# The closing stage's first batch computed inside the last attention step

## The chip, the cores and the metric

The kernel runs on one core of a Trainium2 chip. The metric is device time in microseconds (us) of one execution; several executions of each kernel are timed, and one more is recorded by the hardware profiler. Smaller is better.

## The reference

Eight batches of 512 tokens with 256 channels (`x`) and, for each, a context of 1601 rows of 128 channels. In float32:

```python
xn = layernorm(x)
q, k, v    = heads(xn @ Wq + bq), heads(xn @ Wk + bk), heads(xn @ Wv + bv)       # 16 heads of 16
y  = softmax(causal(q k^T / 4)) v
qc, kc, vc = heads(xn @ Wcq + bcq), heads(ctx @ Wck + bck), heads(ctx @ Wcv + bcv)
y  = y + softmax(qc kc^T / 4) vc
x2 = x + (y @ Wp + bp)
xn = layernorm(x2)
c  = in_c
for t in range(8):                         # a recurrence over the batch axis
    f, i = sigmoid(xn[t] @ wf.T + c @ uf.T + bf), sigmoid(xn[t] @ wi.T + c @ ui.T + bi)
    g    = tanh(xn[t] @ wc.T + c @ uc.T + bc)
    c    = f * c + i * g
out = x2 + tanh(xn @ wo.T + c @ uo.T + bo)
```

## The kernel before, in words

Five engines run in parallel, each through its own instruction stream in order, and meet at semaphores. There is no planner at run time; the order on each engine is that of the program. Three stages follow each other.

**Stage A** normalises `x`, projects it and the context, and writes queries, keys and values to memory.

**Stage B, attention.** 32 steps: eight batches `b` times four groups `g` of four heads (`batch_b` on every engine). A step goes through 17 tiles of keys, four of the batch's own 512 tokens (cut to the causal part) and 13 of the context. For tile t TensorE computes four scores (`scores`, L905, one PSUM bank per head, banks 0 to 3), ScalarE exponentiates each (`exp_tile`, L744) and so frees its bank, and TensorE multiplies the result with the values into bank 4 (`products`, L926). TensorE's order inside the loop over t is: the four scores of tile t+1, then the products of tile t-1. Between them, in every step but the last, it puts the scores from which VectorE takes the row maxima for the following step (`misc`, L943 to L960, banks 5 to 7). After the self tiles and after the context tiles ScalarE copies bank 4 to `o_sb` (`copy_output`, L762), VectorE turns it (`turn`, L1195) and inverts the sums (`invert`, L1200), GpSimd scales (`scale`, L614) and adds both halves (`add_outputs`, L620), VectorE turns it back (`back`, L1209), and SyncE moves it by four transfers into `y_all` (`move_y`, L453). The second half of these pieces for a step s runs within step s+1, in places given by `OUTPUT_PIECES`. In the last step (b=7, g=3) VectorE has no row maxima to take.

**Stage C, closing.** Eight turns, one per batch. A turn's matmuls on TensorE: 24 of the gates from the normalised rows (`gates_x`, L1045, banks 0 to 5, from the transposed rows `xt2`), 16 with `wo` and 16 that project the next batch's attention output with `Wp` (`tokens_by`, L1024, banks 6 and 7), 24 of the gates from the state `ct` (`gates_c`, L1054), and eight transposes of the next batch's normalised rows `xh` (`x_transposes`, L1014). VectorE makes the residual `x2` of the next batch from the projection and `xb` (`residual`, L1308), its statistics (L1314, L1319), the normalised rows (`normalise`, L1328) and the state. GpSimd makes the factors of the normalisation (`norm_factors`, L546 to L554), keeps `x2` in `x2_all` (L655) and adds the bias row to the loaded input (`add_bias`, `xb` from `xc`, L641). ScalarE copies `xt2` out of PSUM (`evac_xt`, L797), copies the next batch's `y_all` to `yt` (`copy_y`, L792) and applies the gates' tanh (L810). SyncE loads the inputs of batches 1 to 7 into `xc` (L508).

**The seam.** After the last products TensorE projects batch 0 from `y_all` (L1060 to L1063), waits until all of `y_all` has landed (`wait_phase_b`), and transposes the normalised rows of batch 0. VectorE, ScalarE, GpSimd and SyncE also pass `wait_phase_b` before any work of stage C; VectorE then fills `half_cols` and `ct` (L1280, L1283) and makes the residual and normalised rows of batch 0 (L1349 to L1352). The buffers of stage C lie over those of stage B. The weights `wffn` and the input of batch 0, `xc`, are loaded in step g=1 of the last batch, into the place of the buffers of step g=0.

Of the kernel before, what the change touches and what calls it, by code (L numbers as in the profile page):

```python
# [28 lines left out]
B, T, C = 8, 512, 256  # L29
# [3 lines left out]
P = 128  # L33
EPS = 1e-5
MASKED = -1e30
NQ = T // P
# [32 lines left out]
def block_kernel(nc, x, ctx_t, w_proj, w_ctx, w_p, w_ffn, b_cols, b_rows, out):  # L69
# [8 lines left out]
    with es:  # L78
# [55 lines left out]

        with ExitStack() as sd:
            wffn = sb(sd, "wffn", [P, 8, NC, C])
            xc = sb(sd, "xc", [P, NQ, C])
            xb = sb(sd, "xb", [P, NQ, C])
            hx_all = sb(sd, "hx_all", [P, B, NQ, C])
            x2_all = sb(sd, "x2_all", [P, B, NQ, C])  # L140
            x2 = sb(sd, "x2", [P, NQ, C])
            yt = sb(sd, "yt", [P, NC, T])
            xh = sb(sd, "xh", [P, NQ, C])
            xt2 = sb(sd, "xt2", [P, NC, T])
            statc = sb(sd, "statc", [P, NQ, 6])
            mvc = sb(sd, "mvc", [P, NQ, 2])
            lntc = sb(sd, "lntc", [P, 4, NQ])
            gate = [sb(sd, f"gate{i}", [P, NC, T]) for i in range(3)]
            ig = sb(sd, "ig", [P, NC, T])
            fc = sb(sd, "fc", [P, NC, T])  # L150
            ct = sb(sd, "ct", [P, NC, T])
            ct_half = sb(sd, "ct_half", [P, NC, T])
            cu = sb(sd, "cu", [P, NQ, C])
            NF = 4
            fin = [sb(sd, f"fin{i}", [P, NQ, C]) for i in range(NF)]
# [158 lines left out]
        PLACES = G + 1  # L314

# [204 lines left out]
        def _(pool):  # L520
# [102 lines left out]
            def batch_b(b, first):  # L623
                for g in range(HG):
                    s = b * HG + g
                    cut_probs(b, g)
                    if not (first and g == 0):
                        add_outputs(s - 1)
                    scale(0, s)

            batch_b(0, True)
            with pool.Fori(1, B) as b:
                batch_b(b, False)

# [10 lines left out]
            add_bias(0)  # L645
# [4 lines left out]

            def front(t):
                pool.wait_ge(mvc_ready, t + 1)
                norm_factors(t * 3, mvc, lntc, lnc_step, normc_ready)

                nc.gpsimd.tensor_copy(x2_all[:, t, :, :], x2[:, :, :]).then_inc(x2_kept, 1)  # L655
# [14 lines left out]
        def _(act):  # L670
# [142 lines left out]
            evac_xt(0, 2)  # L813
# [12 lines left out]
        def _(pe):  # L826
# [137 lines left out]
            def batch_b(b, first, last):  # L964
                for g in range(HG):
                    head, end = first and g == 0, last and g == HG - 1
                    dealt = dealt_units(end)
                    if not end:

                        pe.wait_ge(qk_loaded[(g + 1) % HG], (b + (g + 1) // HG) * QK_DMAS + QK_DMAS)  # L970
                    for t in range(KTILES):
                        for place in range(PLACES):
                            if place == G:

                                if t:
                                    products(b, g, t - 1)
                                elif not head:
                                    products(*((b, g - 1) if g else (b - 1, HG - 1)), KTILES - 1)
                            elif t + 1 < KTILES:
                                scores(b, g, t + 1, place, True)  # L980
                            elif not end:
                                scores(b + (g + 1) // HG, (g + 1) % HG, 0, place, True)
                            for k, kind in dealt[t * PLACES + place]:
                                misc(b, g, kind, Unit(b, g, k))
                if last:
                    products(b, HG - 1, KTILES - 1)


            pe.wait_ge(qk_loaded[0], QK_DMAS)
            for k, kind in enumerate(PRE_UNITS):  # L990
                misc(-1, HG - 1, kind, Unit(-1, 0, k))

            pe.wait_ge(acc_zeroed, 1)
            for h in range(G):
                scores(0, 0, 0, h, False)
            batch_b(0, True, False)
            with pe.Fori(1, B - 1) as b:
                batch_b(b, False, False)
            batch_b(B - 1, False, True)


            ORDER = (1, 2, 0)

# [32 lines left out]

            def gates_x(t, n2):
# [45 lines left out]
        def _(dve):  # L1083
# [176 lines left out]
            def batch_b(b, first, last):  # L1260
                for g in range(HG):
                    before = (b, g - 1) if g else (b - 1, HG - 1)
                    for item in DVE_ORDER:
                        if len(item) == 2:
                            if not (last and g == HG - 1):
                                misc(b, g, item[1], Unit(b, g, item[0]))
# [153 lines left out]
```

## Time and profile before

| | |
|---|---|
| median of 3 runs | 2058.53 us (2056.63 to 2063.67) |
| the profiled execution | 2058.06 us, span 2056.3 us, mean granted clock of TensorE 0.969 |
| busy: PE (matmul), DVE (VectorE), ACT (ScalarE), POOL (GpSimd) | 1946.7 (95%), 1641.2 (80%), 1252.6 (61%), 347.0 (17%) us |
| PE by line | L926 24%, L905 20%, L948 17% of the chain that ended last; L1045 and L1054 4% each, L1024 3% |

The times are those of whole executions; the span runs from the first to the last instruction that the profiler recorded, and everything quoted with a start time counts from the span's start. PE is TensorE's matmuls, PEld its weight loads, which overlap them; DVE is VectorE, ACT ScalarE, POOL GpSimd, SPq the queue of SyncE. L12 is line 12 of the kernel. Matmuls are pipelined and their ends are modelled, so two matmuls can overlap by some tenths of a microsecond. The granted clock (PEclk) is a share of full speed. A timeline merges like instructions (xN) that follow each other without idle time.

### The profile page before, as it was taken

What the parts mean: (1) busy time and instruction counts of PE and PEld (TensorE: products, weight loads), DVE (VectorE), ACT (ScalarE), POOL (GpSimd) and SP (SyncE); (2) the same over time, 40 slices, a digit from 0 to 9 for tenths busy, and PEclk for the clock granted to TensorE, in tenths of its full rate; (3) what the DMA queues carried; (4) which work ended last, traced back from release to release, by engine and by line L of the source; (5) the groups of instructions that cost most, each with busy time, mean ns of one, the idle gap of its engine ahead of it and who ended that gap; (6) DMA issues with size and microseconds to landing.
All of it is one profiled execution on the core that took longest, in us unless ns stands there. A gap on an engine that the chain in (4) does not pass through costs nothing.

```text
span 2056.3 us, 38846 instructions
## 1 busy us (share of the span) xinstructions
PE 1946.7 (95%) x10784; PEld 730.5 (36%) x10784; DVE 1641.2 (80%) x3636; ACT 1252.6 (61%) x2544; POOL 347.0 (17%) x449
## 2 busy tenths in 40 slices
PE   6999899999999999999999999999999999699993
PEld 4666323333332333233233323332333332255552
DVE  6888889999898999799889879997999996153445
ACT  3444157777776777677677767776777777321122
POOL 4666520011000000001001000000000111111112
PEclk9999789999999999999999999999999999899997
DMA  4999842222222222222222222322222220000002
GB/s 166 333 333 348 290 112 63 62 64 78 77 77 68 74 63 63 64 63 63 64 63 77 77 64 73 84 63 63 63 63 63 63 78 6 24 21 10 20 0 82
DMA packets 115879, 184.05 MB, mean 90 GB/s; under 512 B 17248, under 2 KB 85344, under 8 KB 115424
## 3 DMA queue, kind: packets, MB, share of 16 engines
q1 hardware_dynamic: 114960, 179.55, 28.0%
q8 instruction: 94, 1.54, 0.3%
q10 hardware_dynamic: 720, 2.11, 0.3%
q14 instruction: 105, 0.86, 0.1%
HBM read 115.18 MB, written 61.68 MB: 86 GB/s over the span
## 4 chain that ended last, share of the span: by engine, by line
PE 88%; DVE 4%; issue 3%; ACT 2%; DMA 1%; POOL 0%; DVEq 0%; SPq 0%; ACTq 0%; POOLq 0%
PE ps L926 24%; PE ps L905 20%; PE ps L948 17%; PE ps L943 4%; PE ps L1045 4%; PE ps L1054 4%; PE ps L840 4%; PE ps L1024 3%; DVE mx_c L1242 2%; PE ps L852 2%; PE ps L835 2%; PE ps L855 1%; ACT probs L744 1%; PE ps L960 1%; DMA v_d<-v_st 1%
## 5 line engine op out<-in xcount | busy, mean ns | idle before, releaser
L744 ACT ACTIVATE probs<-ps 128x512 f32<-128x512 f32 (+4 forms) x2176 | 1040.5, 572 | 396.1 <-PE ps L905 395.6
L1242 DVE TENSOR_REDUCE mx_c<-ps 128x1 f32<-128x512 f32 x1536 | 957.1, 680 | 104.3 <-PE ps L948 100.5
L948 PE MATMUL ps<-kc_sb,cq_sb 96*128 96x512 bf16 x1536 | 543.2, 391 | 3.2 <-ACT neg L755 2.6
L905 PE MATMUL ps<-cq_sb,kc_sb 98*128 98x512 bf16 (+1 forms) x1664 | 541.1, 379 | 1.7 <-issue 1.3
L926 PE MATMUL ps<-probs,v_sb 128*17 128x512 f32 (+4 forms) x4352 | 539.7, 568 | 1.3 <-issue 0.2
L948 PEld LDWEIGHTS ps<-kc_sb,cq_sb 96*128 96x128 bf16 x1536 | 123.7, 97 | 465.2 <-issue 217.8
L1231 DVE CUSTOM_DVE_ANT_0 ps<-ps,mask_qk 128x128 f32<-128x128 f32 (+3 forms) x512 | 236.0, 519 | 60.7 <-PE ps L943 56.6
L905 PEld LDWEIGHTS ps<-cq_sb,kc_sb 98*128 98x128 bf16 (+1 forms) x1664 | 161.8, 99 | 185.9 <-ACT probs L744 50.4
L607 POOL TENSOR_SCALAR_AFFINE_SELECT probs<-probs 128x512 f32<-128x512 f32 x128 | 81.2, 634 | 860.2 <-ACT probs L744 860.1
L943 PE MATMUL ps<-k_sb,q_sb 96*128 96x128 bf16 (+3 forms) x512 | 136.3, 323 | 13.9 <-DVE mx_s L1231 12.2
L905 PE MATMUL ps<-q_sb,k_sb 98*128 98x256 bf16 (+3 forms) x512 | 126.4, 316 | 13.5 <-issue 13.5
L926 PEld LDWEIGHTS ps<-probs,v_sb 128*17 128x17 f32 (+1 forms) x4352 | 72.5, 95 | 180.2 <-ACT probs L744 114.5
L810 ACT ACTIVATE gate<-ps,half_cols 128x512 f32<-128x512 f32 x32 | 22.0, 687 | 172.0 <-PE ps L1054 172.0
L614 POOL TENSOR_TENSOR o_t<-o_t,rec 128x256 f32<-128x256 f32 x64 | 39.7, 620 | 496.0 <-DVE rec L1200 496.0
L1045 PE MATMUL ps<-xt,wffn 128*128 128x512 f32 x192 | 86.2, 606 | 8.2 <-ACT xt L797 8.2
L1297 DVE TENSOR_TENSOR hx_all<-ps,rows 128x512 f32 (+1 forms) x16 | 11.1, 692 | 101.8 <-PE ps L1024 101.8
L840 PE MATMUL ps<-xt,wproj 128*128 128x512 f32 x192 | 90.2, 592 | 0.0
L943 PEld LDWEIGHTS ps<-k_sb,q_sb 96*128 96x128 bf16 x512 | 42.6, 100 | 123.1 <-issue 64.9
L1054 PE MATMUL ps<-ct,wffn 128*128 128x512 f32 x192 | 83.7, 592 | 0.0
L1231 DVE DVE_READ_ACCUMULATOR2_ANT mx_s<- 128x1 f32 x512 | 72.1, 141 | 0.0
L905 PEld LDWEIGHTS ps<-q_sb,k_sb 98*128 98x128 bf16 x512 | 49.2, 102 | 62.6 <-issue 27.9
L1130 DVE TENSOR_TENSOR v_st<-ps,rows 128x256 f32<-128x256 f32 (+1 forms) x136 | 50.9, 412 | 21.1 <-PE ps L852 10.5
(96 smaller groups left out, 1457.8 us busy)
## 6 DMA issues: line engine op xcount, KB each, us to landing
kc_sb<-kc_d SPq DMA_DIRECT2D x192, 200.1 KB, 3.1
kc_d<-kc_st SPq DMA_DIRECT2D x16, 1200.8 KB, 6.4
v_d<-v_st SPq DMA_DIRECT2D x8, 2312.0 KB, 11.0
v_sb<-v_d SPq DMA_DIRECT2D x32, 578.0 KB, 4.3
k_sb<-k_d SPq DMA_DIRECT2D x192, 64.0 KB, 2.7
q_sb<-q_d SPq DMA_DIRECT2D x192, 64.0 KB, 2.5
cq_sb<-cq_d SPq DMA_DIRECT2D x192, 64.0 KB, 2.3
ctx_in<-in_ctx_t SPq DMA_DIRECT2D x8, 800.5 KB, 13.0
```

The source lines that it names most:

```text
L607: nc.gpsimd.affine_select(out=diagonal, in_=diagonal, compare_op=ALU.is_ge, fill=0.0, base=0, pattern=[[0, G], [1, P]], channel_multiplier ...
L744: nc.scalar.activation(buf[0:keys, h, lo:T], ps[0:keys, h, lo:T], ACT.Exp, scale=float(1.0 / np.sqrt(D))).then_inc(probs_ready, 1)
L840: mm = nc.tensor.matmul(ps[:, bank, :], wproj[:, (W_Q, W_K, W_CQ)[which], k, m * P:(m + 1) * P], xt[:, k, :], start=(k == 0), stop=(k == N ...
L905: nc.tensor.matmul(ps[0:keys, h, lo:T], lhs[g][0:ROWS_M, h, j * P:j * P + keys], rhs[g][0:ROWS_M, h, lo:T], start=True, stop=True).then_in ...
L926: mm = nc.tensor.matmul(ps[32 * h:32 * h + DA, ACC_BANK, lo:T], v_sb[g % 2][0:keys, t, h, :], buf[0:keys, h, lo:T], start=first, stop=last ...
L943: mm = nc.tensor.matmul(bank[:, at:at + w], q_sb[ng][0:ROWS, h, qt * P:w], k_sb[ng][0:ROWS, h, 0:w], start=True, stop=True)
L948: mm = nc.tensor.matmul(bank[:, :], cq_sb[ng][0:ROWS, h, qt * P:(qt + 1) * P], kc_sb[ng][0:ROWS, h, c * BANK:(c + 1) * BANK], start=True, ...
L1024: mm = nc.tensor.matmul(bank[:, tt * C:(tt + 1) * C], src_t[:, c, t * P:(t + 1) * P], w[:, c, :], start=(c == 0), stop=(c == NC - 1))
L1045: nc.tensor.matmul(ps[:, m * 3 + k, :], wffn[:, g, c, m * P:(m + 1) * P], xt2[:, c, :], start=(c == 0), stop=False)
L1054: mm = nc.tensor.matmul(ps[:, m * 3 + k, :], wffn[:, U_OFF + g, c, m * P:(m + 1) * P], ct[:, c, :], start=False, stop=(c == NC - 1))
L1231: ins = nc.vector.tensor_tensor_reduce(out=bank[:, at:at + w], in0=bank[:, at:at + w], in1=mask_qk[:, T - w:T], scale=1.0, scalar=MASKED, ...
L1242: nc.vector.tensor_reduce(out=mx_c[:, c, qt * G + h:qt * G + h + 1], in_=bank[:, :], op=ALU.max, axis=AX.X).then_inc(used, 1)
```

## The change

The projection, the residual, the statistics, the normalised rows, their transposes and the copy to `xt2` of batch 0 move from the seam into the last attention step (b=7, g=3).

- TensorE: the projection of batch 0 follows the products of tile 1 (`PROJECT_TILE` = 2 counts the turn of the tile loop), the eight transposes follow the products of tile 7 (`XT_TILE` = 8). Behind the step TensorE waits for the last use of bank 5, for ScalarE's last copy of bank 4 (`o_copied`) and for `wffn`, and no longer for `y_all`.
- VectorE: `first_of_c` (residual, `half_cols`, statistics, `ct`, normalised rows) follows the `back` of the step before; `evac_xt_first` copies `xt2` ahead of the step's last pieces. The order of the fill of `ct` and the statistics changes.
- GpSimd: `add_bias(0)` stands behind the first scaling of step g=2, `factors_c(0)` ahead of the first scaling of step g=3, `keep_x2(0)` behind the stage. The last batch's code stands outside the loop.
- ScalarE: `evac_xt(0, 2)` is gone.
- Buffers: `gate`, `ig` and `fc` trade places with `hx_all`, `x2_all` and `yt`, so that `x2`, `xh`, `xt2`, `ct` and the statistics lie over the buffers of step g=1 of the last batch.

The diff, without the functions that only change their place (`unit_bank`, `transposes`, `tokens_by`, `project`, `x_transposes` on TensorE):

```diff
         with ExitStack() as sd:
             wffn = sb(sd, "wffn", [P, 8, NC, C])
             xc = sb(sd, "xc", [P, NQ, C])
             xb = sb(sd, "xb", [P, NQ, C])
-            hx_all = sb(sd, "hx_all", [P, B, NQ, C])
-            x2_all = sb(sd, "x2_all", [P, B, NQ, C])
+            gate = [sb(sd, f"gate{i}", [P, NC, T]) for i in range(3)]
+            ig = sb(sd, "ig", [P, NC, T])
+            fc = sb(sd, "fc", [P, NC, T])
+            sb(sd, "unused", [P, 64])
             x2 = sb(sd, "x2", [P, NQ, C])
-            yt = sb(sd, "yt", [P, NC, T])
             xh = sb(sd, "xh", [P, NQ, C])
             xt2 = sb(sd, "xt2", [P, NC, T])
+            ct = sb(sd, "ct", [P, NC, T])
...
             ct_half = sb(sd, "ct_half", [P, NC, T])
+            yt = sb(sd, "yt", [P, NC, T])
+            hx_all = sb(sd, "hx_all", [P, B, NQ, C])
+            x2_all = sb(sd, "x2_all", [P, B, NQ, C])
...
+        PROJECT_TILE, XT_TILE = 2, 8
...
+            def factors_c(t):
+                pool.wait_ge(mvc_ready, t + 1)
+                norm_factors(t * 3, mvc, lntc, lnc_step, normc_ready)
+
+            def keep_x2(t):
+
+                nc.gpsimd.tensor_copy(x2_all[:, t, :, :], x2[:, :, :]).then_inc(x2_kept, 1)
+
+            def batch_b(b, first, last):
                 for g in range(HG):
                     s = b * HG + g
                     cut_probs(b, g)
                     if not (first and g == 0):
                         add_outputs(s - 1)
+                    if last and g == HG - 1:
+
+                        factors_c(0)
                     scale(0, s)
...
-            add_bias(0)
+                    if last and g == HG - 2:
+                        add_bias(0)
+
+            batch_b(0, True, False)
+            with pool.Fori(1, B - 1) as b:
+                batch_b(b, False, False)
+            batch_b(B - 1, False, True)
             add_outputs(STEPS - 1)
...
             wait_phase_b(pool)
...
-            front(0)
+            keep_x2(0)
             with pool.Fori(1, B) as t:
                 add_bias(t)
-                front(t)
+                factors_c(t)
+                keep_x2(t)
...
-            evac_xt(0, 2)
             with act.Fori(0, B - 1) as t:
...
                             for k, kind in dealt[t * PLACES + place]:
                                 misc(b, g, kind, Unit(b, g, k))
+                        if end and t == PROJECT_TILE:
+                            for i in range(2):
+                                pe.wait_ge(y_moved[i], HG // 2 * Y_DMAS)
+                                pe.wait_ge(misc_used[i + 1], LAST_USED[i + 1])
+                            tokens_by(y_all[:, 0, :, :], wp, 0)
+                        if end and t == XT_TILE:
+                            x_transposes(0, 1)
                 if last:
                     products(b, HG - 1, KTILES - 1)
...
-            for i in range(2):
-                pe.wait_ge(y_moved[i], HG // 2 * Y_DMAS)
-                pe.wait_ge(misc_used[i + 1], LAST_USED[i + 1])
-            tokens_by(y_all[:, 0, :, :], wp, 0)
-            wait_phase_b(pe)
-            x_transposes(0, 1)
+            pe.wait_ge(misc_used[0], LAST_USED[0])
+            pe.wait_ge(o_copied, STEPS * 2)
             pe.wait_ge(wffn_loaded, 16)
...
+            def first_of_c():
+
+                residual(0, 0, 0)
+                nc.vector.tensor_scalar(half_cols[:, :], cols[:, COL_F:COL_F + 2 * NC], 0.5, None, ALU.mult)
+                dve.wait_ge(statc_done, 1)
+                join_stats()
+                for m in range(NC):
+
+                    nc.vector.tensor_copy(ct[:, m, :],
+                                          cols[:, COL_C0 + m:COL_C0 + m + 1].to_broadcast([P, T])).then_inc(c_ready, 1)
+                normalise(0, None)
+
+            def evac_xt_first():
+                for k in range(NC):
+                    nc.vector.tensor_copy(xt2[:, k, :], take(2, k)).then_inc(cu_used[k], 1)
+
+            def batch_b(b, first, last):
+                for g in range(HG):
+                    before = (b, g - 1) if g else (b - 1, HG - 1)
+                    end = last and g == HG - 1
+                    for item in DVE_ORDER:
+                        if len(item) == 2:
+                            if not end:
+                                misc(b, g, item[1], Unit(b, g, item[0]))
+                        elif not (item[2] and first and g == 0):
+                            output_piece(*item[:2], *(before if item[2] else (b, g)))
+                            if end and item[0] == "back":
+                                first_of_c()
+                    if end:
+                        evac_xt_first()
...
-            wait_phase_b(dve)
-            nc.vector.tensor_scalar(half_cols[:, :], cols[:, COL_F:COL_F + 2 * NC], 0.5, None, ALU.mult)
-            for m in range(NC):
-
-                nc.vector.tensor_copy(ct[:, m, :], cols[:, COL_C0 + m:COL_C0 + m + 1].to_broadcast([P, T])).then_inc(c_ready, 1)
-            dve.wait_ge(c_ready, NC)
...
-            residual(0, 0, 0)
-            dve.wait_ge(statc_done, 1)
-            join_stats()
-            normalise(0, None)
             with dve.Fori(0, B - 1) as t:
```

## Rows read from the trace of the kernel before

**Rows 1.** The chain of waits from 1740 us (start, us, what).

```profile
...
1763.49 2.75 PE ps L926 x24
1766.26 0.61 ACT o_sb L762
...
1772.07 1.95 DMA y_all<-y_t
...
1784.46 1.96 PE ps L1014 x8
1786.43 0.61 ACT xt L797
...
1787.27 12.31 PE ps L1045 x24
1799.58 6.91 PE ps L1024 x32
...
1818.72 10.56 PE ps L1045 x24
...
1848.43 10.56 PE ps L1045 x24
...
```

**Rows 2.** TensorE's waits, 1725 to 1790 us (total, times, longest).

```profile
...
PE ps L1014 <- DVE xh L1328: 14.6, 1, 14.6
...
```

**Rows 3.** Busy time by stretch: length, engines, granted clock (PEclk), DMA share, GB/s.

```profile
...
1770.00:1774.00 4.00, 0.00 (x0) 0.00 (x0) 0.21 (x1) 0.00 (x0) 0.00 (x0) 0.97 0.14 33
1774.00:1778.00 4.00, 0.00 (x0) 0.00 (x0) 3.72 (x12) 0.00 (x0) 0.00 (x0) 0.50 0.41 131
...
1791.00:1792.00 1.00, 1.00 (x4) 0.41 (x3) 0.00 (x0) 0.00 (x0) 0.00 (x0) 1.00 0.00 0
...
```

**Rows 4.** Timeline of the last step (start, us, engine, line, [idle before]).

```profile
...
1737.27 0.84 PE L926 MATMUL ps<-probs,v_sb 128*17 128x384 f32 x8
...
1738.44 1.02 PE L905 MATMUL ps<-cq_sb,kc_sb 98*128 98x512 bf16 x4 [0.33 <-issue]
...
1740.03 0.71 DVE L1209 STREAM_TRANSPOSE y_t<-o_t 128x512 f32<-128x512 f32 x1 [3.46 <-POOL o_t L620]
...
1743.22 21.75 ACT L744 ACTIVATE probs<-ps 128x512 f32<-128x512 f32 x44
...
1750.67 1.04 PE L905 MATMUL ps<-cq_sb,kc_sb 98*128 98x512 bf16 x4
...
1766.12 3.72 PE L1024 MATMUL ps<-wp,y_all 128*128 128x256 f32 x16
...
```

**Rows 5.** Timeline of the closing stage.

```profile
...
1780.13 4.07 DVE L1328 TENSOR_SCALAR xh<-x,lntc 128x256 f32<-128x256 f32 x4 [1.94 <-POOL lntc L554]
1781.02 2.38 POOL L641 TENSOR_TENSOR xb<-xc,rows 128x1024 f32<-128x1024 f32 x1
...
1786.93 1.05 ACT L792 ACTIVATE yt<-y_all 128x1024 f32 x1
...
1816.63 1.04 PE L1014 MATMUL ps<-ident,xh 128*128 128x128 f32 x8
...
```

**Rows 6.** Timeline of ScalarE, one exponential.

```profile
...
1751.16 0.60 ACT L744 ACTIVATE probs<-ps 128x512 f32<-128x512 f32 x1
...
```

**Rows 7.** Line L1328, the normalising instructions: duration ns min/median/max, starts.

```profile
...
L1328 DVE TENSOR_SCALAR xh<-x,lntc x32: 399/402/2437, 1780.1 to 1991.6; 128x256 f32<-128x256 f32 x32
...
```

**Rows 8.** Timeline of GpSimd, steps g=2 and g=3 of the last batch.

```profile
...
1710.31 0.62 POOL L614 TENSOR_TENSOR o_t<-o_t,rec 128x256 f32<-128x256 f32 x1 [12.09 <-DVE rec L1200]
...
1745.12 2.36 POOL L641 TENSOR_TENSOR xb<-xc,rows 128x1024 f32<-128x1024 f32 x1
...
```

**Rows 9.** Timeline of VectorE in step g=2.

```profile
...
1710.15 0.63 DVE L1242 TENSOR_REDUCE mx_c<-ps 128x1 f32<-128x512 f32 x1
...
```

**Rows 10.** Line L508, loads of the later batches' input.

```profile
...
L508 SPq DMA_DIRECT2D xc<-in_x x7: 372/373/401, 1774.4 to 1934.0; - x7
...
DMA to landing us min/median/max: 3.7/3.7/4.0
...
```

More of the change, by code:

```diff
@@ L621, in add_outputs @@
                                         op=ALU.add).then_inc(y_summed, 1)
[L623 to L633, printed above, removed]
             def add_bias(t):
@@ L643, in add_bias @@
                                         op=ALU.add).then_inc(xb_made, 1)
-            add_bias(0)
+            def factors_c(t):
[5 more added lines that the diff above has]
+                for g in range(HG):
+                    s = b * HG + g
+                    cut_probs(b, g)
+                    if not (first and g == 0):
+                        add_outputs(s - 1)
+                    if last and g == HG - 1:
+                        factors_c(0)
+                    scale(0, s)
+                    if last and g == HG - 2:
[4 more added lines that the diff above has]
+            batch_b(B - 1, False, True)
             add_outputs(STEPS - 1)
             wait_phase_b(pool)
[L651 to L655, printed above, removed]
-            front(0)
+            keep_x2(0)
             with pool.Fori(1, B) as t:
                 add_bias(t)
-                front(t)
+                factors_c(t)
+                keep_x2(t)
             with pool.Fori(0, B // NF) as i:
@@ L962, in misc @@
                 mm.then_inc(misc_ready, 1)
[L964 to L1002, printed above, removed]
             def unit_bank(n2, k):
@@ L1258, in _ @@
                 misc(-1, HG - 1, kind, Unit(-1, 0, k))
[L1260 to L1266, printed above, removed]
-                        elif not (item[2] and first and g == 0):
-                            output_piece(*item[:2], *(before if item[2] else (b, g)))
-                if last:
-                    for piece in ("turn", "invert", "back"):
-                        output_piece(piece, 1, b, HG - 1)
-            batch_b(0, True, False)
-            with dve.Fori(1, B - 1) as b:
-                batch_b(b, False, False)
-            batch_b(B - 1, False, True)
-            wait_phase_b(dve)
-            nc.vector.tensor_scalar(half_cols[:, :], cols[:, COL_F:COL_F + 2 * NC], 0.5, None, ALU.mult)
-            for m in range(NC):
-                nc.vector.tensor_copy(ct[:, m, :], cols[:, COL_C0 + m:COL_C0 + m + 1].to_broadcast([P, T])).then_inc(c_ready, 1)
-            dve.wait_ge(c_ready, NC)
             def halve(t):
@@ L1330, in normalise, with batch_b @@
                 ins.then_inc(xh_ready, 1)
+            def first_of_c():
[10 more added lines that the diff above has]
+                    nc.vector.tensor_copy(xt2[:, k, :], take(2, k)).then_inc(cu_used[k], 1)
+            def batch_b(b, first, last):
+                for g in range(HG):
+                    before = (b, g - 1) if g else (b - 1, HG - 1)
+                    end = last and g == HG - 1
+                    for item in DVE_ORDER:
+                        if len(item) == 2:
+                            if not end:
+                                misc(b, g, item[1], Unit(b, g, item[0]))
[5 more added lines that the diff above has]
+                        evac_xt_first()
+                if last:
+                    for piece in ("turn", "invert", "back"):
+                        output_piece(piece, 1, b, HG - 1)
+            batch_b(0, True, False)
+            with dve.Fori(1, B - 1) as b:
+                batch_b(b, False, False)
+            batch_b(B - 1, False, True)
+            wait_phase_b(dve)
             def update(t):
```

34 lines of the change are left out of this document (30 added, 4 removed).

## The prediction

> **What bounds the kernel now.** The chain of waits over the last 320 us comes first, because the change touches only the seam between two stages there. The last attention step ends with TensorE's products at 1763.49 + 2.75 = 1766.24 us. Then comes a run of small work on other engines: ScalarE copies the last accumulator (until 1766.87), VectorE and GpSimd turn, scale and add it, four transfers land in `y_all` at 1774.02, VectorE computes the first batch's residual, statistics and normalised rows, TensorE transposes them from 1784.46, and the first gate matmuls (L1045) start at 1787.27 [rows 1]. So 21 us lie between the last product and the first gate matmul. The table of TensorE's waits puts 14.6 us of it on `xh`, the normalised rows [rows 2]; the projection of batch 0 lies in the rest and is hidden.
>
> The granted clock is read next. It is still 0.97 in the 4 us from 1770 and 0.50 from 1774, after TensorE had stood idle since the projection ended, and it is back at 1.00 from 1791 [rows 3]. In numbers of the chip these are the levels of 2.4 and 1.2 GHz. This shows in the chain: the first 24 gate matmuls take 12.31 us, the next 24 take 10.56 [rows 1], so the low clock costs 1.75 us.
>
> Last, the timeline of the last step, for the price of anything put into it. There ScalarE's exponentials run without a gap, 44 in 21.75 us, 0.494 each or 1.98 for the four of a key tile [rows 4]. TensorE needs about the same per tile. A tile's four scores wait for the banks that the exponentials free, so neither engine is far ahead.
>
> **What the change removes.** After it, TensorE goes from the last product only to ScalarE's copy (`o_copied`, done at 1766.87) and then to the gate matmuls; the wait for `y_all` and the whole chain up to `xt2` are gone from this place. In before, TensorE started 0.24 us after ScalarE's last copy of `xt2` (1786.43 + 0.61 = 1787.04, then 1787.27) [rows 1]; I take the same delay: 1767.1. One turn of the closing loop at full clock takes 1848.43 - 1818.72 = 29.71 us [rows 1], so the second turn would start at 1767.1 + 29.7 = 1796.8 instead of 1818.72. Gross gain: 21.9 us, the 1.75 us of the low clock included. The idle left at the seam is some 0.9 us.
>
> **What it adds, part by part.**
> The projection (16 matmuls, L1024) enters TensorE's stream after the products of tile 1, which end at 1737.27 + 0.84 = 1738.11, ahead of the scores of tile 4 at 1738.44 [rows 4]. At that place TensorE had 0.33 us of idle. The same 16 matmuls took 3.72 us right after the step [rows 4]; in the loop two such groups hold the chain for 6.91, 3.46 each [rows 1]. ScalarE has nothing but these scores to go on with, and no gap later to make it up. So the cost is 3.46 - 0.33 = 3.1 to 3.72 - 0.33 = 3.4; I take 3.2. It waits for no one: what its waits name was done in earlier steps or at tile 1.
>
> The eight transposes enter after the products of tile 7, ahead of the scores that start at 1750.67 [rows 4]. They take 1.04 us in the loop at full clock [rows 5] and 1.96 at the low one [rows 1]. What may hide is little: the exponential that reads the first of these scores starts at 1751.16 [rows 6], 0.49 after the matmul, and four such matmuls take 1.04, 0.26 each, so at most 0.23 is slack. Bounds 0.8 and 1.96; I take 1.0, as the clock row nearest to the step's pace is the full one.
>
> Readiness of what the transposes wait for: from the landing at 1774.02 to the last normalised row at 1780.13 + 4.07 = 1784.20 VectorE and GpSimd took 10.2 us [rows 1, 5], the two fills (`half_cols`, `ct`) that the change moves along included. Started when the projection ends (1738.1 + 3.5 = 1741.6; VectorE is free of `y_t` at 1740.74 [rows 4]) this is done by 1751.8. TensorE arrives at 1741.6 + (1750.67 - 1738.44) = 1753.8. Two microseconds to spare, and probably four: one of the four normalising instructions in each batch took 2.4 us against a median of 0.40 [rows 7], and at 1781.02 to 1783.40 GpSimd was adding `xb` [rows 5]. After the change nothing of GpSimd lies beside them: behind `factors_c` it waits for VectorE's next piece. VectorE's queue behind the new work holds `turn` and `invert` of this step's self half; their next reader is the sum at the step's end, over 10 us away.
>
> The Trainium skill (SBUF — State Buffer, section "Who interferes with whom") says that VectorE and GpSimd share one port pair, held for a whole instruction, the other engine standing still meanwhile. The 2.4 us rows agree with it. The section also says that `tensor_reduce` never takes that pair; by it the `xb` moved below would cost VectorE's reductions nothing and the sum would stay as it is, and if the rule did not hold it would come out at most 2.4 us higher.
>
> `add_bias(0)` (2.36 us on GpSimd [rows 8]) moves from the last step to the step before, behind the scaling at 1710.31 [rows 8], where VectorE is busy with reductions. The one beside that scaling took 0.63 [rows 9], so I take 0; the upper bound is the whole 2.36, and below nothing is excluded, as no path ran through it. The input it needs is asked for a whole step earlier (SyncE, step g=1) and takes about 4 us to land [rows 10].
>
> The two copies to `xt2` move from ScalarE (1.2 us on the old path) to VectorE, which then has nothing before the final `turn`: 0, hidden behind eight more tiles. GpSimd's last attention batch becomes straight code; that and the new buffer addresses I price at 0, with no row that shows a cost.
>
> What is late next: work that still waits for `y_all`. It lands at 1774.02 + 4.2 = 1778.2. ScalarE's copy of batch 1 (1.05 us [rows 5]) is done by 1779.5, and TensorE asks for it at 1771.3 + 10.56 + 3.46 = 1785.3. The input of batch 1 was issued 0.4 after the landing and took 3.7 [rows 10]: 1782.3; `xb` takes 2.4 [rows 5]: 1784.7; VectorE asks for it with half the projection, at 1787. Margins 5.8 and 2.3 us, so nothing takes over.
>
> **The sum.** 21.9 - 3.2 - 1.0 = 17.7 us off the profiled execution's 2058.06 us (span 2056.3, 1.8 around it): 2040.4 us. That execution lies 0.5 below the median of the runs shown, 2058.53, and they spread from 2056.63 to 2063.67.
>
> **The rivals.**
> *The insertion is hidden (2036.2).* Were there spare time on TensorE in the last step, the 4.2 us would cost nothing. For it: a weight load of each tile still waits on ScalarE. The Trainium skill (Perfetto Trace Analysis, section "Identifying the Most-Contended Engine") says that matmul busy time is a poor measure of TensorE's headroom. Against it: ScalarE is without a gap, and the slack seen is at most 0.23 us per tile. Chance 3%.
> *The insertion costs more (about 2044.5).* The low clock returns at the seam (1.75) and `xb` holds up VectorE for its 2.36: 2040.4 + 4.1. For it: the clock did fall here. Against it: it fell after some 4 us of idle, and only 0.9 is left. With parts of it or transposes at 1.96, 2042 to 2046. Chance 15%.
> *The gates still wait for `y_all`, so that the change does only half of what it says (about 2049).* Then they start at 1778.2 + 0.24 = 1778.5 at the low clock. Against 1787.27 that is 8.8 us earlier: 2049.3. Nothing in the new code asks for it on TensorE's side, but a buffer reused too early or an input of batch 1 that is late would act like it. Chance 6%.
> *TensorE stands at tile 8 (slower).* TensorE runs in order, so if the normalised rows are late it stops for them and the exponentials run dry, microsecond for microsecond. The price starts at 2 to 4 us of lateness and outweighs the gain at 17.7 more, some 20 in all. That needs a wait that only the step's end releases; had the rows kept their old time of 1784.20, the nine tiles behind 1750.67 (15.6 us to 1766.24) would follow after the transposes, and the gates would start near 1784.2 + 1.0 + 15.6 + 0.9 = 1801.7, at full clock, 12.7 us later than the old start brought to full clock (1789.0): 2070.8. For it: the chain passes three engines. Against it: each step of it has its inputs by 1742. Chance 3%, and 3% for lateness that just eats the gain.
>
> **How the numbers follow.** The forecast has 70%, with its own range 2038 to 2043. What a measurement can tell from no change is 0.3%, 6.2 us either way of 2058.5. Faster: 70 + 3 + 15 + 6 = 94%; within: 3%; slower: 3%. The range starts at the forecast with the lowest prices (3.1 and 0.8) and a run as low as the fastest shown, 2058.06 - 21.9 + 3.9 - 1.4 = 2038.7, taken down to 2037.5 for part of the first rival, and reaches to 2046 over the second: some 85% lie in it.
>
> **What would show it.** In the changed trace: L1024's first group right behind the products of tile 1, and the first cross scores some 3.2 us later; the eight transposes between two tiles with at most a few tenths of TensorE waiting for `xh`; ScalarE's exponentials with two gaps and no third; the normalising instructions all near 0.4 us; the last product 4.2 us later, near 1770.4; the first gate matmuls near 1771.3, 10.56 us long, the granted clock 1.00 throughout; the closing loop's turns still 29.7. Wrong would be: a long wait of TensorE for `xh` at tile 8, a wait of the gates for `y_all`, a low clock at the seam, a longer step g=2, or a turn of the loop held up by `xb` or `yt`.

## The result

The changed kernel takes 2042.03 us (median of four runs, 2041.33 to 2042.19), the kernel before 2059.27 us (2056.63 to 2063.67) in the same comparison: 17.2 us less, a ratio of 0.9921 with a 95% interval of 0.9906 to 0.9935. The profiled execution took 2042.05 us, span 2040.3. A later comparison gave 2042.25 us (median of five) against 2057.04 us (median of eight), 14.8 us less by the medians, a ratio of 0.9918 [0.9900, 0.9935]. The ratios are those of the fast runs of a comparison and differ a little from those of the medians.

Line numbers have moved: L926 is now L937 (products), L905 L916 (scores), L744 L756 (exponentials), L1024 L995 (projection and `wo` product), L1014 L985 (transposes), L1045 L1063 and L1054 L1072 (gates), L1328 L1316 (normalised rows), L641 L635 (`xb`). One remark on counting: the trace holds two records for each matmul of float32 that is not a transpose. So the "16 matmuls" of the projection are eight instructions, and the "24" of the gates twelve; the prediction took records with the durations of records, which is consistent.

The chain of waits of the changed kernel over the seam (start, us, what), to be held against [rows 1]:

```profile
...
1737.04 3.65 PE ps L995 x16
...
1752.83 1.02 PE ps L985 x8
...
1766.49 2.70 PE ps L937 x24
1769.19 1.20 issue
1770.39 10.56 PE ps L1063 x24
...
1800.09 10.13 PE ps L1063 x23
```

The projection and the transposes now stand within the last step, and the chain goes from the last product through 1.20 us of idle to the gates. In before 21.03 us lay between the two, with VectorE, GpSimd and four transfers in them. TensorE's waits over the same stretch (total, times, longest), against [rows 2]: the 14.6 us for `xh` are gone.

```profile
...
PE ps L1063 <- issue: 1.2, 1, 1.2
...
```

The timeline around the two insertions (start, us, engine, line, idle before in brackets), against [rows 4]:

```profile
...
1736.20 0.84 PE L937 MATMUL ps<-probs,v_sb 128*17 128x384 f32 x8
...
1740.53 1.03 PE L916 MATMUL ps<-cq_sb,kc_sb 98*128 98x512 bf16 x4
...
1741.00 4.03 ACT L756 ACTIVATE probs<-ps 128x512 f32<-128x512 f32 x8 [4.34 <-PE ps L916]
...
1745.46 1.38 DVE L1316 TENSOR_SCALAR xh<-x,lntc 128x256 f32<-128x256 f32 x4 [1.47 <-POOL lntc L560]
...
1752.76 1.09 PE L985 MATMUL ps<-ident,xh 128*128 128x128 f32 x8
1753.69 1.03 PE L916 MATMUL ps<-cq_sb,kc_sb 98*128 98x512 bf16 x4
1754.16 13.81 ACT L756 ACTIVATE probs<-ps 128x512 f32<-128x512 f32 x28 [0.81 <-PE ps L916]
...
```

ScalarE has two gaps, 4.34 us ahead of tile 4 and 0.81 behind the transposes. The normalised rows are done at 1745.46 + 1.38 = 1746.84, and TensorE takes them up at 1752.76.

Starts cannot be compared directly, as the profiles differ by microseconds long before the seam (from 1731.98 to 1742.59 for the same products in the runs below). So every run is read from the start of the products of tile 1 (A), the end of the last product (B), the start of the second turn's gates (C) and the end of the span (D):

| kernel | A to B | B to C | A to C | C to D |
|---|---|---|---|---|
| before (A 1737.27, B 1766.24, C 1818.72) | 28.97 | 52.48 | 81.45 | 237.6 |
| after (A 1736.20, B 1769.19, C 1800.09) | 32.99 | 30.90 | 63.89 | 240.2 |

The step got 4.02 us longer, the seam 21.58 shorter: 17.56 us gained. The profiled span fell by 16.0: to the 17.56 come 1.07 us by which this profile was ahead at A already, and 2.6 us are lost behind C. Their place is the last 16 records of matmuls. First the kernel before, then the changed one:

```profile
...
2024.65 3.72 PE L1024 MATMUL ps<-wffn,ct 128*128 128x256 f32 x16 [3.50 <-DVE ct L1346]
...
```

```profile
...
2006.03 6.37 PE L995 MATMUL ps<-wffn,ct 128*128 128x256 f32 x16 [3.50 <-DVE ct L1376]
...
```

The granted clock tells why (length of the stretch, busy engines, PEclk, DMA share, GB/s). Before, then after:

```profile
...
2026.00:2028.00 2.00, 2.00 (x11) 1.74 (x10) 0.69 (x1) 0.00 (x0) 0.00 (x0) 1.00 0.00 0
...
```

```profile
...
2004.00:2006.00 2.00, 0.00 (x0) 0.00 (x0) 1.87 (x3) 0.00 (x0) 0.00 (x0) 0.65 0.00 0
2006.00:2008.00 2.00, 1.97 (x5) 1.61 (x6) 0.00 (x0) 0.00 (x0) 0.00 (x0) 0.50 0.00 0
...
```

TensorE waits 3.50 us there in both kernels, for the last state. Before, the clock stays at the upper level; after, it falls within the wait to the lower one, and 3.72 us become 6.37. At the seam itself it is the other way round: it was 0.50 from 1774 [rows 3] and is 1.00 now:

```profile
...
1774.00:1778.00 4.00, 4.00 (x11) 1.82 (x10) 0.00 (x0) 0.00 (x0) 0.00 (x0) 1.00 0.16 37
...
```

### The profile page after: what moved, and what is told of

It reads as the page before. It is cut to its first block, busy times and chain, and to the rows that moved or that the text cites. A ratio compares the mean times of both kernels' runs of the same rounds, so it can differ in the third digit from the quotient of the medians.

```text
span 2040.3 us, 38820 instructions
## 1 busy us (share of the span) xinstructions
PE 1945.1 (95%) x10784; PEld 730.4 (36%) x10784; DVE 1639.7 (80%) x3638; ACT 1252.0 (61%) x2542; POOL 348.1 (17%) x449
## 4 chain that ended last, share of the span: by engine, by line
PE 90%; DVE 4%; issue 3%; ACT 2%; DMA 1%; POOL 0%; DVEq 0%; ACTq 0%; SPq 0%; POOLq 0%
PE ps L937 24%; PE ps L916 21%; PE ps L959 18%; PE ps L954 4%; PE ps L1063 4%; PE ps L1072 4%; PE ps L851 4%; PE ps L995 3%; DVE mx_c L1256 2%; PE ps L863 2%; PE ps L846 2%; PE ps L866 1%; PE ps L971 1%; ACT probs L756 1%; PE ps L964 1%
## 5 line engine op out<-in xcount | busy, mean ns | idle before, releaser
L756 ACT ACTIVATE probs<-ps 128x512 f32<-128x512 f32 (+4 forms) x2176 | 1040.7, 571 | 399.5 <-PE ps L916 399.0
L916 PE MATMUL ps<-cq_sb,kc_sb 98*128 98x512 bf16 (+1 forms) x1664 | 541.0, 379 | 1.0 <-issue 0.6
L937 PE MATMUL ps<-probs,v_sb 128*17 128x512 f32 (+4 forms) x4352 | 539.7, 568 | 1.3 <-issue 0.2
L916 PEld LDWEIGHTS ps<-cq_sb,kc_sb 98*128 98x128 bf16 (+1 forms) x1664 | 162.0, 99 | 183.5 <-ACT probs L756 48.9
L916 PE MATMUL ps<-q_sb,k_sb 98*128 98x256 bf16 (+3 forms) x512 | 126.1, 315 | 14.8 <-issue 14.8
L937 PEld LDWEIGHTS ps<-probs,v_sb 128*17 128x17 f32 (+1 forms) x4352 | 72.5, 95 | 180.4 <-ACT probs L756 113.1
L1063 PE MATMUL ps<-xt,wffn 128*128 128x512 f32 x192 | 84.5, 596 | 8.5 <-ACT xt L809 7.3
L1072 PE MATMUL ps<-ct,wffn 128*128 128x512 f32 x192 | 83.7, 592 | 0.0
L916 PEld LDWEIGHTS ps<-q_sb,k_sb 98*128 98x128 bf16 x512 | 48.8, 101 | 63.3 <-issue 28.3
```

Source lines behind the costliest of these rows:

```text
L756: nc.scalar.activation(buf[0:keys, h, lo:T], ps[0:keys, h, lo:T], ACT.Exp, scale=float(1.0 / np.sqrt(D))).then_inc(probs_ready, 1)
L916: nc.tensor.matmul(ps[0:keys, h, lo:T], lhs[g][0:ROWS_M, h, j * P:j * P + keys], rhs[g][0:ROWS_M, h, lo:T], start=True, stop=True).then_in ...
L937: mm = nc.tensor.matmul(ps[32 * h:32 * h + DA, ACC_BANK, lo:T], v_sb[g % 2][0:keys, t, h, :], buf[0:keys, h, lo:T], start=first, stop=last ...
L1063: nc.tensor.matmul(ps[:, m * 3 + k, :], wffn[:, g, c, m * P:(m + 1) * P], xt2[:, c, :], start=(c == 0), stop=False)
L1072: mm = nc.tensor.matmul(ps[:, m * 3 + k, :], wffn[:, U_OFF + g, c, m * P:(m + 1) * P], ct[:, c, :], start=False, stop=(c == NC - 1))
```

## The experiments

**The gates wait for `y_all` again.** One line ahead of the waits behind the step, on TensorE:

```diff
+            wait_phase_b(pe)
             pe.wait_ge(misc_used[0], LAST_USED[0])
             pe.wait_ge(o_copied, STEPS * 2)
```

> The changed kernel, with TensorE again waiting for all of y_all between the last product and the first gate matmuls. In the changed kernel the last product ended at 1769.19, the gates started at 1770.39 and y_all landed near 1777.9 (ScalarE and GpSimd went on at 1778.0 to 1778.2). Theory (the gain is the removed wait; the moved work is ready long before): the gates start 7.7 us later relative to the last product, 8.9 instead of 1.2, and if the granted clock falls in that idle stretch the first 24 gate matmuls take about 12.3 instead of 10.56: 7.7 to 9.5 us slower than the changed kernel, at the least 6 us faster than before. Rival (the gain comes from the moved work alone, the wait for y_all is hidden behind other waits): no more than 2 us slower than the changed kernel. For the closing stage's last group of 16 matmuls (6.39 us there, 3.73 before): it shows whether a shift in time by some 9 us changes it.

```profile
...
1766.37 2.75 PE ps L937 x24
...
1777.42 13.62 PE ps L1063 x24
...
1810.18 10.56 PE ps L1063 x24
...
```

The gates start 8.30 us behind the last product instead of 1.20, 7.1 later, and run at the low clock: 13.62 us instead of 10.56. B to C becomes 41.06, 10.2 us more than in the changed kernel and a little above the expected 9.5, because the low clock lasted longer than it did in before (until about 1783.6, 6.2 us into the gates, against 3.5). The whole took 2050.93 us in a single run, 8.9 more than the changed kernel and 7.3 less than the 2058.18 of before beside it. So the rival, a wait that is hidden anyway, falls. Of the 21.6 us at the seam nearly half depend on TensorE no longer waiting for `y_all`, 3.1 of them through the low clock that comes with that wait (13.62 - 10.56); the rest is work that is done earlier.

**A second set of transposes in the step.**

```diff
                         if end and t == XT_TILE:
                             x_transposes(0, 1)
+                        if end and t == XT_TILE + 3:
+                            pe.wait_ge(misc_used[0], LAST_USED[0])
+                            for n in range(NC * NQ):
+                                nc.tensor.transpose(ps[:, 5, (n % NQ) * P:(n % NQ + 1) * P],
+                                                    xh[:, n % NQ, (n // NQ) * P:(n // NQ + 1) * P], ident[:, :])
```

> The changed kernel with eight more transposes of the same rows on TensorE, into a bank that nothing reads, three tiles after the eight of the change. Theory (the last step has no spare time on TensorE, whatever is put in is paid in full): the scores behind them start 0.9 to 1.0 us later and the step's end is 0.9 to 1.0 us later than in the changed kernel. Rival (the step's tiles have slack, the first insertion was dear only because the pipeline was disturbed): under 0.4 us.

```profile
...
1754.10 1.02 PE ps L985 x8
...
1760.89 1.03 PE ps L1039 x8
...
1768.67 2.70 PE ps L937 x24
1771.37 1.20 issue
...
```

From the first transposes to the gates 17.27 + 1.20 us (1754.10 to 1772.57, 18.47), in the changed kernel 17.56 (1752.83 to 1770.39): 0.91 us for 1.03 of work (2043.19 us, one run). At this place the step pays what is put into it, less 0.1 us.

**The low clock of the seam alone.** The kernel before, with matmuls whose result nobody reads, behind the projection:

```diff
             tokens_by(y_all[:, 0, :, :], wp, 0)
+            for n in range(32):
+                nc.tensor.matmul(ps[:, 0, :], wp[:, 0, 0:P], y_all[:, 0, 0, :], start=True, stop=True)
             wait_phase_b(pe)
```

> The kernel before with 32 more matmuls of 512 columns on TensorE in the seam (13.8 us by the gates' pitch, into a bank that nothing reads) while it waits for the first batch's normalised rows. Theory (of the 21.9 us of gross gain, 1.75 is the low clock of the first gate matmuls and the rest is the wait): first 24 gate matmuls 10.56 us instead of 12.31, transposes 1.04 instead of 1.96, their start unchanged near 1784.5: 2 to 2.7 us faster from the last product to the second turn, no more. Rival (the clock level matters more widely, or the added matmuls delay the chain): a gain above 4 us, or none.

```profile
...
1772.12 27.63 PE L1065 MATMUL ps<-y_all,wp 128*128 128x512 f32 x64
1799.59 1.04 PE L1014 MATMUL ps<-ident,xh 128*128 128x128 f32 x8
...
```

The size was wrong: 32 matmuls are 64 records and ran until 1799.6, past the rows they were to wait beside; 2073.43 us. It says only that transposes and gates run at 1.04 and 10.56 us when TensorE has been busy. With 16:

> The kernel before with 16 more matmuls of 512 columns in the seam. The run with 32 showed that each counts as two of the trace's records and lasts 0.86 us, so that 32 took 27.6 us and held TensorE until 1799.6; 16 should take 13.8 us and end shortly before the normalised rows, 14.6 us after the projection. Theory (1.75 us of the gross gain is the low clock of the first gate matmuls, and 0.9 that of the transposes lies on the same chain): transposes 1.04 instead of 1.96, the first 24 records of the gates 10.56 instead of 12.31; from the last product to the second turn's start 49.8 to 50.6 us, against 52.5 (1766.24 to 1818.72) in before. Rival (the clock was not what made them slow, or the clock falls in the remaining idle microsecond): 52 us or more.

```profile
...
1762.90 2.75 PE ps L926 x24
...
1785.98 10.56 PE ps L1045 x24
...
1815.69 10.56 PE ps L1045 x24
...
```

The added matmuls end before the rows are ready, B to C is 1815.69 - 1765.65 = 50.04 us against 52.48, inside the expected band: 2.44 us of the seam were the low clock (1.75 in the gates, the rest in the transposes and behind them), and 50.04 - 30.90 = 19.1 the wait itself. The run took 2056.68 us, before beside it 2061.06, one execution each.

**Before once more.**

> The kernel before, unchanged, profiled a second time. In its first profile the last 16 records of matmuls took 3.72 us at the full clock; in the changed kernel and in three runs after it they took 6.37, 5.19, 5.41 and 6.44 behind the same 3.5 us of idle, once in a kernel that has the old seam. Theory (whether the clock falls in that idle differs from execution to execution and has nothing to do with the change; the first profile of before was one of those without): it can come out at either, and anything above 3.8 us decides for the theory. Rival (the change brings the low clock there): 3.7 us again. The start of the stretch is also read: the changed kernel's profile ran 1.1 us ahead of before's already at 1590 us.

```profile
...
1763.24 2.75 PE ps L926 x24
...
1818.58 10.56 PE ps L1045 x24
...
```

```profile
...
2024.50 3.72 PE L1024 MATMUL ps<-wffn,ct 128*128 128x256 f32 x16 [3.50 <-DVE ct L1346]
```

The seam repeats (B to C 1818.58 - 1765.99 = 52.59). The last group took 3.72 us again, which is what the rival expected. Over all profiles: 3.72 in both of before; 6.37 and 5.15 in the two of the changed kernel; 5.19, 5.41, 6.62 and 5.41 in its variants that leave the last wait alone; but also 6.44 and 5.41 in the two runs with the old seam and matmuls added in it. So the fall goes neither with the old seam nor with the new order, and not with a clock that stayed up at the seam either (the run in which the gates waited for `y_all` had the low clock at both places). Nor does the clock fall at a fixed distance from the start of the idle: in the eight profiles it fell 2.1 to 4.9 us behind it, and in three of them (second transposes, 16 matmuls in the old seam, order at the seam) only 0.4 to 1.4 us after the last group had begun to run. What decides it stays open.

**Work in the last wait.** The changed kernel, with seven matmuls into bank 0 ahead of the last product, then with three:

```diff
+            pe.wait_ge(gates_read, B * GATES + 1)
+            for n in range(7):
+                nc.tensor.matmul(ps[:, 0, :], wffn[:, 0, 0, 0:P], xt2[:, 0, :], start=True, stop=True)
             pe.wait_ge(c_ready, NC * (B + 1))
             tokens_by(ct, wffn[:, U_OFF + 3, :, :], n2 + 1)
```

> The changed kernel with seven more matmuls of 512 columns (3.0 us by the gates' pitch of 0.43) while TensorE waits 3.5 us for the last state, into a bank that nothing reads. In the changed kernel the granted clock fell to the lower level in that wait and the last 16 matmuls took 6.39 us, 3.73 before. Theory (the idle lets the clock fall, and 2.66 us of the gain are given back there): the last group takes 3.7 us again and the whole is 2.66 us faster than the changed kernel, near 2039.4. Rival (the low clock there has another cause than this idle stretch, such as the matmuls before it): the group stays at 6.4 us and the time at 2042 or above.

```profile
...
1998.42 10.46 PE L1072 MATMUL ps<-ct,wffn 128*128 128x512 f32 x24
2008.72 6.17 PE L1094 MATMUL ps<-xt,wffn 128*128 128x512 f32 x14
2014.73 3.62 PE L995 MATMUL ps<-wffn,ct 128*128 128x256 f32 x16
```

The group is back at 3.62 us, but the seven, sized by records like the 32 above, last 6.17 us and delay it: 16.31 us after the start of the gates ahead of it instead of 13.97. The median was 2041.10 us, 0.9 less than the changed kernel's; with TensorE busy in that wait the clock stayed at 1.00, and the remedy was too long. That the idle alone decides is not shown, as the kernel before keeps the clock through the same idle. With three:

> The changed kernel with three matmuls of 512 columns (2.6 us, six records of 0.43) in the 3.5 us wait for the last state; with seven (14 records, 6.17 us) the last group took 3.62 us but started 2.3 us late. Theory: the group starts 13.97 us after the start of the last gate group, as in the changed kernel, and takes 3.7 us instead of 6.37: 2.7 us faster, 2039.4. Rival (0.9 us of idle are enough for the low clock to come): 5 us or more, no gain.

```profile
...
1992.19 10.46 PE L1072 MATMUL ps<-ct,wffn 128*128 128x512 f32 x24
2002.49 2.74 PE L1094 MATMUL ps<-xt,wffn 128*128 128x512 f32 x6
2006.16 3.72 PE L995 MATMUL ps<-wffn,ct 128*128 128x256 f32 x16 [0.93 <-DVE ct L1379]
```

The group starts after 13.97 us, waits 0.93 and takes 3.72. The median was 2038.43 us against 2042.25 for the changed kernel beside it; 2.7 was expected, and the 3.8 seen are no more certain than the spread of the runs (2035.72 to 2039.75, against 2038.38 to 2043.28). C to D is 237.6 us, the value of before.

**The same matmuls in parts.**

```diff
+        PROJECT_PLACES = {2: (0,), 3: (1, 2), 4: (3, 4), 5: (5,), 6: (6,), 7: (7,)}
+        XT_PLACES = {11: (0, 1), 12: (2, 3), 13: (4, 5), 14: (6, 7)}
...
-                            tokens_by(y_all[:, 0, :, :], wp, 0)
-                        if end and t == XT_TILE:
-                            x_transposes(0, 1)
+                        for n in PROJECT_PLACES.get(t, ()) if end else ():
+                            q, c = divmod(n, NC)
...
+                        for n in XT_PLACES.get(t, ()) if end else ():
```

> The changed kernel with the same matmuls spread over the last step: the projection in eight parts over tiles 2 to 7 of TensorE's loop, the eight transposes two at a time over tiles 11 to 14. Inserted whole they cost 3.16 + 0.93 us; a second set of transposes cost 0.92 of its 1.02, so that some 0.1 us hides at each place. Theory (each tile has its own slack of 0.1 us, and 0.3 to 0.5 in the self tiles where TensorE waits, and an insertion smaller than that is free): from the second self tile's products to the step's last product 31 to 32 us instead of 33.0, 1.0 to 2.0 us faster. Rival (the order of exponentials and scores leaves nothing to hide in): 33 us or more.

```profile
...
1731.98 0.84 PE L939 MATMUL ps<-probs,v_sb 128*17 128x384 f32 x8
...
1747.41 1.05 PE L918 MATMUL ps<-cq_sb,kc_sb 98*128 98x512 bf16 x4
...
1753.56 1.03 PE L918 MATMUL ps<-cq_sb,kc_sb 98*128 98x512 bf16 x4
...
1755.78 1.03 PE L918 MATMUL ps<-cq_sb,kc_sb 98*128 98x512 bf16 x4
...
1761.17 2.77 PE L939 MATMUL ps<-probs,v_sb 128*17 128x512 f32 x24
...
```

A to B is 1763.94 - 1731.98 = 31.96 us, at the near end of what was expected, and the reason is only partly the one put forward. The projection costs 2.03 us in parts (A to the scores at 1747.41, 15.43, against 13.40 in before, 1737.27 to 1750.67) instead of 3.16. What is hidden lies behind tile 1 and in the tiles around ScalarE's copy of bank 4, where TensorE waits anyway. In the plain context tiles there is nothing to hide in: with two transposes each, they last 2.22 us (1753.56 to 1755.78) against 1.96, which is the full 0.26 of the two. "Each tile has its own slack of 0.1 us" was wrong: all four pairs were paid in full, and the transposes in parts cost 31.96 - 28.97 - 2.03 = 0.96 us altogether, no less than the 0.93 they cost whole. The single run took 2036.96 us, but it was 4.2 us ahead of the changed kernel at A already.

**The order at the seam.**

```diff
-            pe.wait_ge(misc_used[0], LAST_USED[0])
-            pe.wait_ge(o_copied, STEPS * 2)
             pe.wait_ge(wffn_loaded, 16)
-            with pe.Fori(0, B - 1) as t:
+            for k in range(NC):
+                pe.wait_ge(cu_used[k], 2)
+            tokens_by(xt2, wffn[:, 3, :, :], 2)
+            pe.wait_ge(misc_used[0], LAST_USED[0])
+            pe.wait_ge(o_copied, STEPS * 2)
+            gates_x(0, 2)
+            project(1, 3)
+            gates_c(0)
+            x_transposes(1, 4)
+            with pe.Fori(1, B - 1) as t:
```

> The changed kernel with the first turn's order on TensorE altered: the 16 records of the wo product (banks 6 and 7, which nothing of the last step holds) come ahead of the 24 of the gates, so that they run while ScalarE copies bank 4. In the changed kernel TensorE idles 1.20 us there. Theory (the idle waits only for bank 4): the last product to the second turn's start takes 0.7 to 1.2 us less than the 30.9 (1769.19 to 1800.09) of the changed kernel. Rival (the idle is made of the waits and the loop's entry themselves): within 0.3 of 30.9.

```profile
...
1768.06 2.70 PE ps L937 x24
1770.76 3.65 PE ps L995 x16
1774.41 10.30 PE ps L1063 x24
...
1800.41 10.56 PE ps L1063 x24
...
```

No idle is left: B to C is 1800.41 - 1770.76 = 29.65 us, 1.25 less (2041.35 us, one run). So the 1.20 us at the seam can be covered by work that does not need bank 4. Of them, 0.66 lie ahead of the end of ScalarE's copy in the changed kernel (1769.19 to 1769.85). What the 0.54 behind it are made of is not shown, because this run also takes the first turn out of the loop, and with it the loop's entry away from the seam.

**All of it together.** The parts of the projection at tiles 2, 4, 5 and 6 of the loop, the transposes whole at tile 11, the order at the seam, and three matmuls in the last wait:

```diff
+        PROJECT_PLACES = {2: (0,), 4: (1, 2), 5: (3, 4, 5), 6: (6, 7)}
+        XT_PLACES = {11: range(8)}
```

> The changed kernel with three alterations together: the projection of the first batch in parts over the tiles around ScalarE's copy of bank 4 (one part behind the products of tile 1, seven behind those of tiles 3 to 5), with the eight transposes whole, three tiles later; the wo product ahead of the gates in the first turn; three matmuls (2.6 us) in the 3.5 us wait for the last state. From the runs before: the projection costs 1.9 to 2.1 us instead of 3.16, the transposes 0.9 as before, the seam loses its 1.25 us of idle, the last group takes 3.7 instead of 6.4. Theory: 1.1 + 1.25 + 2.7 = 5.0 us faster than the changed kernel unaltered, 2037 us against 2042. Rival (the parts interfere: rows ready too late at the transposes' new place, or the last group's gain is eaten by the added matmuls as in the run with seven): 2 us or less.

> The changed kernel once more, for the difference to the run of the three alterations on the same chip, and for a second profile: 2041 to 2043 us, ratio 0.991 to 0.993; the last group of 16 records at the low clock again (5 to 6.6 us) if that belongs to the changed kernel, 3.7 if it changes between executions.

```profile
...
1768.26 2.70 PE ps L939 x24
1770.96 3.65 PE ps L997 x16
...
1800.61 10.56 PE ps L1078 x24
...
```

The last group of the unaltered changed kernel in the same comparison:

```profile
...
2008.46 5.15 PE L995 MATMUL ps<-wffn,ct 128*128 128x256 f32 x16 [3.50 <-DVE ct L1376]
```

A (1738.84) to B is 32.12 us, B to C 29.65, C to D 237.6. The median is 2036.48 us, the ratio to before 0.9894 [0.9875, 0.9913]; the unaltered changed kernel beside it took 2042.25, A to B 32.99, B to C 30.88, and its last group was at the low clock again (5.15 us). So the three alterations give 5.8 us by the medians and 0.9 + 1.2 + 1.4 = 3.5 us by the two profiles (2.7 at the end in place of 1.4 where the low clock lasts as in the first profile); 5.0 had been expected, with 1.1 where the step gave 0.9. The runs of the two lie at 2034.87 to 2039.88 and 2038.38 to 2043.28 us. It beats both kernels.

## Why the prediction came out as it did

The forecast was 2040.4 us, and 17.7 us less than before; measured were 2042.0 and 17.2. Step by step:

- *The gap at the seam was the wait, and it goes.* Confirmed in two ways: with the wait put back 10.2 us return, and the old seam with the clock kept up still takes 50.04 of 52.48 us.
- *Gross gain 21.9.* Measured 21.58. The term that was a little off is the start behind ScalarE's copy: 0.24 us were taken over from the old start behind `xt2`, and it was 0.54 (1769.85 to 1770.39). More waits and the loop's entry stand there; no run tells which of them it is.
- *Projection 3.2.* 3.16: the scores of tile 4 start 4.33 us after A instead of 1.17.
- *Transposes 1.0.* 0.93 (from the scores of tile 4 to those of tile 10, 1740.53 to 1753.69, 13.16 us, against 12.23 in before), and 0.91 for the second set.
- *The insertion is hidden* (the first rival): refuted by the second set of transposes. What showed it ahead of time was that ScalarE had no gap in that stretch. The Trainium skill (Perfetto Trace Analysis, "Identifying the Most-Contended Engine") says that matmul busy time is not a good measure of how close TensorE is to its roofline. Here the busy TensorE had 0.1 us of room for the transposes, and 1.1 us more for the projection once it was spread around ScalarE's copy.
- *The insertion costs more* (the second rival, 2042 to 2046 where it holds in part). The measured 2042.0 lies at its edge, but neither of its causes came: the gates ran at 1.00 in 10.56 us, and `xb` held nothing up.
- *Readiness.* 2 to 4 us of margin were expected and 5.9 were there: from the end of the projection (1740.69) to the rows 6.15 us instead of 10.2. The four normalising instructions took 1.38 us of it instead of 4.07, with no GpSimd instruction beside them. The Trainium skill (SBUF — State Buffer, "Who interferes with whom") names `tensor_scalar` among the operations that can take the port pair which VectorE shares with GpSimd, and the trace agrees.
- *`xb` in step g=2 costs nothing.* The step lasts 46.12 us (the first cuts of two successive steps, 1684.70 and 1730.82) as it did before (1685.78 and 1731.89, 46.11). The reductions beside `xb` took their 0.63 us (seven in 4.42). The same section of the Trainium skill says that `tensor_reduce` never contends for that pair on this chip, and the trace agrees:

```profile
...
1684.70 0.64 POOL L613 TENSOR_SCALAR_AFFINE_SELECT probs<-probs 128x512 f32<-128x512 f32 x1 [20.96 <-ACT probs L756]
...
1709.82 2.35 POOL L635 TENSOR_TENSOR xb<-xc,rows 128x1024 f32<-128x1024 f32 x1
1730.82 0.64 POOL L613 TENSOR_SCALAR_AFFINE_SELECT probs<-probs 128x512 f32<-128x512 f32 x1 [18.65 <-ACT probs L756]
...
```

```profile
...
1709.07 0.63 DVE L1256 TENSOR_REDUCE mx_c<-ps 128x1 f32<-128x512 f32 x1
1710.25 4.42 DVE L1256 TENSOR_REDUCE mx_c<-ps 128x1 f32<-128x512 f32 x7 [0.55 <-PE ps L959]
```

- *What is late next.* `xb` of batch 1 is done at 1782.02 + 2.36 = 1784.38, and VectorE asks for it at 1786.17: 1.8 us to spare, 2.3 expected. The loop's turns are 29.71 us as before.
- *"The granted clock 1.00 throughout" failed.* It holds at the seam, and fails at the last product, 230 us later, where the clock of before had stayed up. That end stands nowhere in the sum: it was taken to be untouched, with 3.72 us for the last group in the profile of before. The loss, 2.65 us in the first profile and 1.4 in the second, is the largest error of the prediction.

The distance from 17.7 to the measured 17.2 is smaller than that loss. By the intervals of the two first profiles the change gives 17.56 - 2.6 = 15.0 us; the medians differ by 17.2 in one comparison and by 14.8 in the other, and executions of the kernel before spread over 7 us. The start of the runs scatters too (1.07 us at A between the two first profiles). So the good agreement of the total is in part luck; the intervals A to B and B to C are what carries the argument.

## What to carry to other kernels

At a seam between two stages, look for the engine that waits for a chain of small instructions on others, and move that chain beside the stage ahead, even if its matmuls must be paid there in full: 4.0 us paid, 21.6 returned. Sum such a change from the landmarks around it, not from the start of the trace, and put what remains of an insertion where the engine waits anyway (here around ScalarE's copy of the accumulator). Then go through the rest of the trace for other idle stretches of TensorE: the price of one can change without any edit beside it, as that of the last wait did here.

## What was not expected of the hardware

The same 3.50 us of TensorE's idle ahead of the last product left the granted clock at 1.00 in both profiles of before, and was followed by a fall to 0.50 in eight profiles of other kernels, with 1.4 to 2.9 us lost on 3.72. In five of the eight it fell within the idle, in three after TensorE had been at work again for 0.4 to 1.4 us. Three matmuls in that wait, with 0.93 us of idle left, left it at 1.00 in both kernels that had them, and so did seven without idle. Idle of 1.2 us at the seam never brought it down, and neither did 0.89 us in the old seam with 16 matmuls added.
